# The expert stage of a routed feed-forward net, batches in a hardware loop instead of unrolled

### What is the reference?

```python
k = n_tok // E                                   # E = 8 experts
Sm = softmax(xf @ Wr + br)
G_t, idx_t = top_k(Sm.T, k);  G, idx = G_t.T, idx_t.T
tokens = xf[idx]
mid = silu(einsum('keh,ehf->kef', tokens, W_up[group]) + b_up[group])
out = einsum('kef,efh->keh', mid, W_down) + b_down
y = zeros_like(xf).at[idx].add(G[..., None] * out)
```

### What does the change do?

All four engines' programs of this stage go round a hardware loop (`Fori`) over the batches instead of being written out 8 times; waits then compare with a value worked out from the loop's register. Since matmuls and the other instructions of the loop take fixed addresses, GpSimd now copies the batch's part of `xT` and `rate` into one buffer each (`xb`, `rb`), and VectorE accumulates into one buffer `y`, which GpSimd copies to `g.f`. GpSimd fills `xb` and `rb` once the batch before has its last "up" and "wt" matmuls and its `y` finished; the first step "wt" of TensorE waits for that; the first write of `y` waits until the batch before has been copied out. "bias" moves from behind the up projections of group 0 to directly behind "wt".

`r.count` makes a semaphore with helper waits: `y_ready(b, "y")` waits for batch b's event and `y_ready(b, "y", 1)` for the one before it; `give_credit` supplies the events that precede batch 0.

```diff
--- before.py
+++ after.py
@@ -3720,34 +3720,55 @@
 
         UP = [("up", q, c) for q in range(NGRP) for c in range(NC)]
         DN = [("dn", q, t) for q in range(NGRP) for t in range(2)]
-        USES = [("wt",)]
+        USES = [("wt",), ("bias",)]
         for q in range(NGRP):
             USES += [("up", q, c) for c in range(NC)]
-            if q == 0:
-                USES.append(("bias",))
-            else:
+            if q:
                 USES += [("dn", q - 1, t) for t in range(2)]
         USES += [("dn", NGRP - 1, t) for t in range(2)]
         NB = 8
         USES += [("spare", i) for i in range(-len(USES) % NB)]
         with stage(nc, name) as r:
+            xb = r.sb("xb", [P, SEQ])
+            rb = r.sb("rb", [P, TT, E])
             rT = r.sb("rT", [E, SEQ])
             mid = r.sb("mid", [P, 2, NC, SEQ])
+            y = r.sb("y", [P, TT, C])
             ring = r.banks("ring", [r.ps(f"ring{i}", [P, 512]) for i in range(NB)], USES)
+            passed = r.sem("passed")
+            xb_ready = r.count("xb_ready", ["x"])
+            y_ready = r.count("y_ready", ["y"])
+            y_taken = r.count("y_taken", ["y"])
             block = r.block()
 
             @block.sync
             def _(e):
                 r.give_credit(e)
 
+            @block.gpsimd
+            def _(e):
+                with e.Fori(0, BATCH) as b:
+                    e.wait_ge(*ring.written(b, ("up", NGRP - 1, NC - 1), 1))
+                    e.wait_ge(*ring.written(b, ("wt",), 1))
+                    e.wait_ge(*y_ready(b, "y", 1))
+                    e.sem_inc(passed, 1)
+                    e.tensor_copy(xb[:], xT[:, bass.ds(b, 1), :].rearrange("p o c -> p (o c)"))
+                    e.tensor_copy(rb[:], rate[:, bass.ds(b * TT, TT), :])
+                    e.drain().then_inc(xb_ready.sem, 1)
+                    e.wait_ge(*y_ready(b, "y"))
+                    e.sem_inc(passed, 1)
+                    e.tensor_copy(g.f[:, bass.ds(b * TT, TT), :], y[:]).then_inc(y_taken.sem, 1)
+
             @block.tensor
             def _(e):
-                for b in range(BATCH):
+                with e.Fori(0, BATCH) as b:
                     for step in USES:
                         kind = step[0]
                         bank, full = ring.at(step), ring.full_of(step)
                         need = [ring.free(b, step)]
-                        if kind == "bias":
+                        if kind == "wt":
+                            need.append(xb_ready(b, "x"))
+                        elif kind == "bias":
                             need.append(ring.read(b, ("wt",)))
                         elif kind == "dn":
                             need += [ring.read(b, ("up", step[1], c)) for c in range(NC)]
@@ -3760,14 +3781,14 @@
                             continue
                         if kind == "wt":
                             for tt in range(TT):
-                                o = e.transpose(bank[0:E, tt * P:tt * P + P], rate[:, b * TT + tt], g.ident[:])
+                                o = e.transpose(bank[0:E, tt * P:tt * P + P], rb[:, tt], g.ident[:])
                         elif kind == "bias":
                             for tt in range(TT):
                                 o = e.matmul(bank[:, tt * P:tt * P + P], rT[:, tt * P:tt * P + P], bd[:], start=True, stop=True)
                         elif kind == "up":
                             _, q, c = step
                             f0, n = chunks[c]
-                            o = e.matmul(bank[0:n], wu[:, q, f0:f0 + n], xT[:, b], start=True, stop=True)
+                            o = e.matmul(bank[0:n], wu[:, q, f0:f0 + n], xb[:], start=True, stop=True)
                         else:
                             _, q, t = step
                             for k in range(2):
@@ -3804,13 +3825,14 @@
 
             @block.vector
             def _(e):
-                for b in range(BATCH):
+                with e.Fori(0, BATCH) as b:
                     for step in USES:
                         kind = step[0]
                         bank, empty = ring.at(step), ring.empty_of(step)
                         if kind == "bias":
+                            e.wait_ge(*y_taken(b, "y", 1))
                             e.wait_ge(*ring.written(b, step))
-                            e.tensor_copy(g.f[:, b * TT:b * TT + TT, :], bank.rearrange("p (t c) -> p t c", t=TT)).then_inc(empty, 1)
+                            e.tensor_copy(y[:], bank.rearrange("p (t c) -> p t c", t=TT)).then_inc(empty, 1)
                             e.drain()
                         elif kind == "dn":
                             _, q, t = step
@@ -3820,12 +3842,12 @@
                                     tt = 2 * t + k
                                     col = 256 * k + x * C
                                     ex_ = 2 * q + x
-                                    y, share = g.f[:, b * TT + tt], rate[:, b * TT + tt, ex_:ex_ + 1]
-                                    o = e.scalar_tensor_tensor(y, bank[:, col:col + C], share, y,
+                                    o = e.scalar_tensor_tensor(y[:, tt], bank[:, col:col + C], rb[:, tt, ex_:ex_ + 1], y[:, tt],
                                                                ALU.mult, ALU.add)
                                 if x:
                                     o.then_inc(empty, 1)
                                 e.drain()
+                    e.drain().then_inc(y_ready.sem, 1)
 
 
 def combine(nc, g, name, x_in, x_out, mixed, again):
```

### What did one profiled run look like?

How to read it: one execution, slowest core, us unless ns; L and a number is a source line. 1 busy time by engine, 2 the same in 40 slices (tenths; PEclk the granted TensorE clock), 3 DMA queues, 4 the chain that set the end, 5 groups by cost and what they waited for, 6 DMA issues and landing times. The chain is left out here.

```text
span 8205.8 us, 242803 instructions
## 1 busy us (share of the span) xinstructions
PE 6736.6 (82%) x92858; PEld 4765.9 (58%) x92858; DVE 5520.2 (67%) x11702; ACT 4940.9 (60%) x10669; POOL 4346.0 (53%) x3828
## 2 busy tenths in 40 slices
PE   5777999999999999999999779997888857744368
PEld 2335666666666666666666568885555523322246
DVE  6885776777777677677677647775676658862633
ACT  5545777777787777777777634444777745511112
POOL 5775665666666566666566425554444447733000
PEclk8888999999999999999999889998999978866579
DMA  3321111111111111111111110000000023333001
GB/s 130 128 98 55 40 40 49 40 40 49 42 40 47 45 39 40 53 38 41 49 40 39 53 46 6 6 6 24 17 20 19 14 98 138 131 114 91 7 16 31
DMA packets 234612, 413.58 MB, mean 50 GB/s; under 512 B 42120, under 2 KB 125792, under 8 KB 214560
## 3 DMA queue, kind: packets, MB, share of 16 engines
q1 hardware_dynamic: 225776, 377.91, 14.6%
q10 hardware_dynamic: 1584, 15.21, 0.5%
q0 software_dynamic: 6144, 5.25, 0.4%
HBM read 208.77 MB, written 32.18 MB: 29 GB/s over the span
## 5 line engine op out<-in xcount | busy, mean ns | idle before, releaser
L769 POOL TENSOR_TENSOR L0f_qr<-L0f_qs,L0f_table 128x512 f32<-128x512 f32 x776 | 989.2, 1275 | 453.1 <-ACT L0f_qs L810 352.3
L1024 PE MATMUL L0f_ring<-L0f_wqkv,L0f_hT 128*128 128x512 f32 x2324 | 1171.9, 610 | 41.2 <-ACT L0f_hT L805 37.5
L776 POOL TENSOR_TENSOR L0f_qr<-L0f_qr,L0f_m 128x512 f32<-128x512 f32 x776 | 984.8, 1269 | 161.8 <-issue 106.3
L840 ACT ACTIVATE L0f_scores<-L0f_scores,L0f_nmx,L0f_rn 128x64 f32<-128x64 f32 x3072 | 982.5, 400 | 130.5 <-DVE L0f_nmx L945 129.3
L1081 PEld LDWEIGHTS L0f_o<-L0f_pT,L0f_vmix 64*64 64x64 f32 x18480 | 759.1, 137 | 155.4 <-issue 132.6
L1081 PE MATMUL L0f_o<-L0f_pT,L0f_vmix 64*64 64x32 f32 x18480 | 801.4, 221 | 45.6 <-ACT L0f_pT L848 31.3
L783 POOL TENSOR_TENSOR L0f_qr<-L0f_qr,L0f_rn 128x512 f32<-128x512 f32 x388 | 396.3, 1042 | 688.0 <-DVE L0f_rn L937 686.7
L1081 PE MATMUL L0f_o<-L0f_pT,L0f_vb 64*64 64x32 f32 x6160 | 750.6, 221 | 1.2 <-issue 1.0
L914 DVE TENSOR_TENSOR L0f_m<-L0f_ring,L0f_table 128x512 f32<-128x512 f32 x776 | 524.1, 685 | 253.3 <-ACT L0f_qs L810 243.9
L1081 PEld LDWEIGHTS L0f_o<-L0f_pT,L0f_vb 64*64 64x64 f32 x6160 | 604.2, 137 | 1.2 <-issue 1.2
L922 DVE TENSOR_REDUCE L0f_ssq<-L0f_sq 128x8 f32<-128x512 f32 x776 | 509.5, 675 | 75.9 <-ACT L0f_sq L815 71.2
(11 more groups left out here) (540 smaller groups left out, 17185.0 us busy)
## 6 DMA issues: line engine op xcount, KB each, us to landing
L0f_vmix<-L0f_vb SPq DMA_DIRECT2D x768, 128.0 KB, 2.5
L0a_bc_all<-L0a_bc_rows SPq DMA_DIRECT2D x32, 2048.0 KB, 11.3
L2a_bc_all<-L2a_bc_rows SPq DMA_DIRECT2D x32, 2048.0 KB, 11.1
L0f_vmix<-L0f_vb SPq DMA_DIRECT2D x672, 64.0 KB, 2.0
L1f_vmix<-L1f_vb SPq DMA_DIRECT2D x96, 128.0 KB, 2.3
L0f_wqkv<-L_ffn_wqkv_dram SPq DMA_DIRECT2D x7, 1536.0 KB, 6.2
L2f_parts<-L2f_zero ACTq DMA_DIRECT2D x8, 1088.0 KB, 12.1
n_s<-mixer_out SPq DMA_DIRECT2D x32, 256.0 KB, 5.1
```

The source lines that it names most:

```text
L769: e.tensor_tensor(rotated, qs[:, q % QN], spread(cos, 1, 8), ALU.mult).then_inc(cosed.sem, 1)
L776: e.tensor_tensor(rotated, rotated, m2[:, q % SN], ALU.add).then_inc(added.sem, 1)
L840: a = e.activation(s_ps[:, s, h, j], s_ps[:, s, h, j], ACT.Exp, bias=nmx[:, s, col:col + 1], scale=rn[:, tt, 2 * u, col:col + 1])
L1024: e.matmul(bank[:], hT[:, tt * P:tt * P + P], wqkv[:, layer % 2, col:col + 512], start=True, stop=True).then_inc(full, 1)
```

### How long did it take before?

| | before |
|---|---|
| median of 3 runs | 8217.61 us (8208.27 to 8223.44) |
| profiled execution, its own time | 8208.27 us |
| its span, first to last instruction | 8205.8 us |
| mean granted TensorE clock | 0.914 |
| TensorE matmul busy | 6736.6 us, 82% |
| VectorE busy | 5520.2 us, 67% |
| ScalarE busy | 4940.9 us, 60% |
| GpSimd busy | 4346.0 us, 53% |

### What was expected?

The prediction took TensorE to set the pace, busy for all 33.00 us of a 33 us stretch. Its terms, 28 + 2 + 7 + 6 + 4 = 47 us slower, gave 8264 us, range 8243 to 8295 us.

### What happened to the run time?

The edit cost 0.74% of the run time.

| | before | changed |
|---|---|---|
| median | 8215.69 us (8208.27 to 8223.44, 4 runs) | 8275.12 us (8267.30 to 8283.17, 4 runs) |
| profiled execution, its own time | 8208.27 us | 8268.05 us |
| its span | 8205.8 us | 8266.2 us |
| last transposes of the stage ahead to the first memset of the stage behind | 7908.31 to 8178.71: 270.40 us | 7905.81 to 8239.78: 333.97 us |

The ratio is 1.0074, 95% interval 1.0061 to 1.0087: slower by 59 us. The last line puts all of it into the changed stage, 63.6 us more; the stage only began 2.5 us earlier in this execution.

The account below looks back on a forecast made before the run.

Parts of the forecast that it names:

- The closed chain between batches: Between two batches, TensorE idles 4.0 us while VectorE's last adds and GpSimd's copies finish; 7 turns, 28 us.
- First fill and last copy: One fill at the stage's start and one copy to f at its end add 2 us.
- The bias step waits for the rates: Directly behind the transposes, the bias step waits for ScalarE's copy: some 0.9 us in each of 8 batches, 7 us.
- The clock: Pauses may lower TensorE's clock at the turns: up to 1.7 us a turn, half of it taken, 6 us.
- Waits on register values: In the loop, waits on register values may cost TensorE 0.5 us a batch, 4 us.
- The way out named in the prediction: Looped program loads less code, so loading stalls elsewhere vanish and outweigh the chain: about 8200 us; chance of faster 0.03.

### Why was the prediction right, and which of its terms were off?

The forecast was 8264 us within 8243 to 8295 us, 47 us slower; measured were 8275.12 us, 59 us slower (ratio 1.0074, interval 1.0061 to 1.0087). The direction and the mechanism held. Main cause: GpSimd's copies through single buffers, and the bias step right behind the transposes, make TensorE, which was busy without a break, wait twice in every batch, 3.2 and 2.0 us, and the waits bring its clock to half speed for 6.8 us of a batch. With two buffers for each of the three tiles and the bias step behind the first up projections, still in a hardware loop, the kernel took 8220.97 us against 8222.98 us for the kernel before on the same chip (ratio 0.9998, 0.9988 to 1.0007).

That the sum came so near is in part luck: two terms were too high (the pause between batches and the waits on register values, 9 us together) and two too low (the bias step's wait and the clock, 21 us together).

**The closed chain between batches (forecast 4.0 us a turn, 28 us).** Right in kind, somewhat large. The pause before the transposes is 3.2 us in each of the 7 turns, 23 us: VectorE's four adds 1.29 us, the copy out 0.62 us, the copy in 0.62 us, the rates 0.21 us, and some 0.5 us of hand-overs. Rates, hand-overs and the loop turn together had been estimated at 1.5 us, from no row; they are 0.7 us. With the same programs written out for the 8 batches the pause was 3.11 us instead of 3.22 us, so the loop turn and the register waits of GpSimd are worth 0.1 us.

**First fill and last copy (forecast 2 us).** From the last transposes of the stage ahead to the first of this one 4.63 us instead of 3.03 us, and from the end of VectorE's last add to the next stage 2.95 us instead of 1.73 us: 2.8 us.

**The bias step waits for the rates (forecast 0.9 us a batch, 7 us).** This term was mis-sized. The pause is 2.03 us, 16 us in 8 batches. The missing part is a table load of 1.28 us ahead of the copy on ScalarE. Each round of the loop has one load ahead of its first Copy and one ahead of its first Silu: 16 in 8 rounds, where the written-out kernel before had one in the stage. With the load out of this pause, by writing the loops out or by letting VectorE copy the rates, the pause was 0.77 and 0.86 us, about what was forecast. The copy's 0.59 us was read from a row in which no load stood, and that the loop would bring one was not seen. The Trainium skill, page "ScalarE activation tables: per-element evaluation and per-set limits", section "Table sets in the compiler and the runtime", says that the back end places the loads per block. The traces agree: with the loops written out, and all else as in the changed kernel, the 16 loads were one again, and with two batches to a round they were 8 in 4 rounds.

**The clock (forecast 0.9 us a turn, half of 1.7 us, 6 us).** Mis-sized most. The forecast took one pause and half of what the stage's start had shown. In the changed kernel the granted clock falls in the second pause and stays at 0.50 for 6.8 us; the bias and the first twelve up matmuls take 2.54 us more a turn, 18 us in 7 turns. With the bias step put back where it had been, the 3.2 us pause alone still brought the clock down, but for 3.4 us only; that kernel was 0.41% slower than the one before (0.27% to 0.55%) instead of 0.74%. So, undone in this order, roughly 27 us of the stage's 64 us belong to the bias step's new place and 37 us to the buffers. The new place together with two buffers was not run, so what it costs by itself stays open.

**Waits on register values (forecast 0.5 us a batch, 4 us).** Nothing on TensorE; the 0.5 us had come from no row. In the loop with two buffers a batch takes 32.81 us, the same as in the kernel before, written out. The Trainium skill, page "Runtime: NRT & Kernel Launch", section "Instruction fetch mechanics", warns that a taken branch whose target lies outside the engine's fetched pages stalls until the target is loaded. These traces show no such stall: the loop with two buffers runs at 32.81 us a batch, branches included.

**The way out named in the prediction, less code to load making up for it,** did not come: the instruction queues moved 12.17 + 2.90 MB instead of 12.29 + 2.93 MB, and the stages ahead ended 2.5 us earlier, while four executions of the kernel before lie 15 us apart.

The terms measured in the trace, 23 + 3 + 16 + 18 us, give 60 us of the stage's 63.6 us. The rest, some 4 us, lies in the transitions between matmul groups, 0.36 us a turn, and in the first batch, where the bias took 2.07 us instead of 1.15 us and the first six up matmuls 4.69 us instead of 4.07 us.

**What looks like the cheapest remedy is none.** The table load sits visibly in a pause of TensorE, 8 times 1.28 us. Yet two kernels without it there gained next to nothing: with all loops written out the stage took 332.4 us, with VectorE copying the rates instead of ScalarE 333.2 us, in the changed kernel 334.0 us (whole programs 8277.94 and 8281.18 us, 55 and 58 us over the kernel before instead of 59 us). In both the pause fell to 0.8 or 0.9 us, but the clock fell earlier, inside the pause before the transposes, and stayed at half for 10.24 us instead of 6.83 us. The full-clock stretch between was 30.72 us instead of 34.13 us, so that the sum, 40.96 us, and with it the turn, stayed what it was. Why the stretches have these lengths stays open; that they do is in the granted clock of all three traces.

### What carries over to other kernels?

When a written-out sequence becomes a loop, ask what the loop's fixed addresses bring: a copy through one buffer closes a chain over all engines at each turn, and on an engine that was busy throughout every link of that chain is time. A second buffer, with the bias step at its old place, took all of it away here; the loop itself cost nothing that could be measured. And before a pause is mended piece by piece, look at the granted clock around it: as long as another pause in the same round brings the clock down, what is saved in one can return as slow matmuls in the next.

### What did the runs show of the hardware that was not expected?

- A shorter pause did not mean less time at half clock. In one round with two pauses of 3.2 and 2.0 us the half-clock stretch was 6.8 us; with pauses of 3.1 and 0.8 us it was 10.2 us; with 3.2 us alone 3.4 us.
- Three kernels with different pauses had nearly the same turn: 40.96 us in the changed kernel's later turns (8156.80 to 8197.76 us), 40.96 us with the loops written out (8165.62 to 8206.58 us), 40.96 us with the rates copied by VectorE (8171.15 to 8212.11 us). In each the half-clock and the full-clock stretch of a turn add up to it: 6.83 + 34.13 us, 10.24 + 30.72 us and again 10.24 + 30.72 us.
- A turn of a hardware loop and waits on register values added 0.1 us to a pause of GpSimd (3.22 us against 3.11 us written out), and nothing to a TensorE that was kept supplied (32.81 us a batch either way).
- In a loop that holds both Copy and Silu, ScalarE loaded a table twice a round, 1.28 us each, 16 loads in 8 rounds; the same instructions written out had one load in all.
